# Top-k cross-attention: one more of a chunk's four score marks made by ScalarE instead of VectorE

**Profile.** One profiled execution on the slowest core, in us unless ns is written; L12 is line 12 of the kernel. 1 busy time (PEld: TensorE's weight loads), 2 busy tenths in 40 slices (PEclk: granted clock), 3 DMA queues, 4 the chain that ended last, 5 costly groups with the idle time before them and its releaser, 6 DMA issues. The chain is left out here.

```text
span 3891.2 us, 68356 instructions
## 1 busy us (share of the span) xinstructions
PE 3272.1 (84%) x18661; PEld 1421.2 (37%) x18662; DVE 2802.1 (72%) x9321; ACT 2370.3 (61%) x3825; POOL 209.2 (5%) x691
## 2 busy tenths in 40 slices
PE   6667588887787788849779999999976999999979
PEld 5455233333333333335432322222233333333346
DVE  3435799899999899942268888888865777777731
ACT  1322588788888788821127777777753666666631
POOL 0001000000000000010000000000010000000011
PEclk8657799899999889979979999999987999999989
DMA  4522200000000000000140000000004000000000
GB/s 136 164 74 66 74 9 16 9 9 9 17 9 9 9 9 16 2 33 0 44 138 17 17 17 17 17 17 9 17 1 130 16 16 15 15 15 15 15 1 22
DMA packets 85065, 120.38 MB, mean 31 GB/s; under 512 B 13072, under 2 KB 70426, under 8 KB 84253
## 3 DMA queue, kind: packets, MB, share of 16 engines
q1 hardware_dynamic: 79613, 111.25, 9.4%
q10 hardware_dynamic: 5152, 5.71, 0.5%
HBM read 66.70 MB, written 49.69 MB: 30 GB/s over the span
## 5 line engine op out<-in xcount | busy, mean ns | idle before, releaser
L919 DVE TENSOR_REDUCE part_max<-ps 128x1 f32<-128x1024 f32 (+1 forms) x1024 | 1085.8, 1101 | 217.5 <-PE ps L788 208.6
L887 ACT ACTIVATE work<-ps 128x512 f32<-128x512 f32 (+1 forms) x1856 | 1046.8, 595 | 314.9 <-PE ps L804 268.5
L804 PE MATMUL ps<-q_stack,k_stack 99*128 99x512 bf16 (+1 forms) x1856 | 662.1, 388 | 45.6 <-ACT work L887 30.6
L788 PE MATMUL ps<-k_stack,q_stack 97*128 97x512 bf16 (+1 forms) x2048 | 559.6, 366 | 51.5 <-DMA k_stack<-k_rows 44.2
L1244 ACT ACTIVATE work<-ps 128x512 f32<-128x512 f32 (+1 forms) x832 | 465.5, 601 | 185.7 <-PE ps L1142 184.9
L817 PE MATMUL ps<-work,v_head 128*32 128x512 f32 (+1 forms) x3712 | 536.3, 608 | 0.0
L1139 PE MATMUL ps<-q_stack,k_stack 99*128 99x512 bf16 (+1 forms) x832 | 341.9, 411 | 136.9 <-ACT work L1244 120.1
L1304 DVE MAX8 cand<-hT 128x8 f32<-128x80 f32 (+1 forms) x2560 | 419.7, 227 | 33.8 <-ACT hT L1228 33.0
L1304 DVE MAX8 cand<-scratch 128x8 f32<-128x80 f32 (+1 forms) x2560 | 410.6, 227 | 43.6 <-ACT scratch L1228 34.9
L804 PEld LDWEIGHTS ps<-q_stack,k_stack 99*128 99x128 bf16 (+1 forms) x1856 | 154.7, 97 | 696.8 <-ACT work L887 602.1
L1118 PE MATMUL ps<-k_stack,q_stack 97*128 97x512 bf16 (+1 forms) x1024 | 240.7, 362 | 132.9 <-ACT scratch L1228 55.9
(11 more groups left out here) (181 smaller groups left out, 3234.7 us busy)
## 6 DMA issues: line engine op xcount, KB each, us to landing
q_stack<-q_rows SPq DMA_DIRECT2D x64, 384.0 KB, 3.7
q_rows<-work SPq DMA_DIRECT2D x32, 384.0 KB, 2.5
k_stack<-k_rows SPq DMA_DIRECT2D x32, 384.0 KB, 4.4
k_rows<-work SPq DMA_DIRECT2D x28, 384.0 KB, 2.5
k_stack<-k_rows SPq DMA_DIRECT2D x32, 300.2 KB, 4.1
q_rows<-work SPq DMA_DIRECT2D x32, 256.0 KB, 2.9
k_rows<-work SPq DMA_DIRECT2D x28, 256.0 KB, 2.9
q_stack<-max_T SPq DMA_DIRECT2D x384, 1.0 KB
```

The source lines that it names most:

```text
L788: last = nc.tensor.matmul(ps[:, bank + (k0 - lo) // 512, 0:w], q_stack[0:A_ROWS, e, q:q + P], k_stack[0:A_ROWS, e, k0:k0 + w], start=True, ...
L804: nc.tensor.matmul(out, k_stack[0:B_ROWS, e, u * P:u * P + w], q_stack[0:B_ROWS, e, c * QC:(c + 1) * QC], start=True, stop=True).then_inc( ...
L887: act.activation(probs[0:w, slot_of(e, c, u), :], ps[0:w, bank_of(e, c, u), :], ACT.Exp).then_inc(p_ok, 1)
L919: nc.vector.reduce_max(part_max[:, c % 2, a:a + 1], s, axis=AX.X).then_inc(a_read, 1)
```

**Timings so far.**

| | before |
|---|---|
| median of 3 runs | 3888.73 us |
| profiled execution, time | 3892.69 us |
| profiled execution, span | 3891.2 us |
| TensorE's mean granted clock (share of full) | 0.906 |
| busy, 900 to 1100 us: PE / DVE / ACT | 161.64 / 187.62 / 165.12 us of 200 |

**Reference program.**

```python
scores = jnp.einsum('bqhd,bkhd->bhqk', q, k) / jnp.sqrt(jnp.float32(D)).astype(h.dtype)
top_s, top_i = jax.lax.top_k(scores, TOPK)          # TOPK = 16
attn = jax.nn.softmax(top_s, axis=-1)
vg = jnp.take_along_axis(v_bh[:, :, None, :, :], top_i[..., None], axis=3)
o = jnp.einsum('bhqk,bhqkd->bqhd', attn, vg).reshape(B, L, C)
```

**Patch.** Row 2's mark goes from VectorE to ScalarE, between the exponentials of blocks 6 and 7. GpSimd prepares a third threshold, each in a column of its own, and the semaphore counts follow.

```diff
-        thr_steep = sb("thr_steep", [P, QT // 2])
+        thr_steep = sb("thr_steep", [P, QT])
...
                     def steep(at, i):
                         g = number(at)
                         pool.wait_ge(t_step, 3 * (QT * g + i) + 3)
-                        wait(pool, marks_a, QT // 2 * (g - 1) + i // 2 + 1)
+                        wait(pool, marks_a, 3 * (g - 1) + i)
...
                         if cur:
                             steep(cur, 1)
+                            steep(cur, 2)
...
-                            pe.wait_ge(marks_d, QT // 2 * (g + 1))
-                            pe.wait_ge(marks_a, QT // 2 * (g + 1))
+                            pe.wait_ge(marks_d, g + 1)
+                            pe.wait_ge(marks_a, 3 * (g + 1))
...
-                        wait(act, marks_a if i % 2 else marks_d, QT // 2 * (g - 1) + i // 2 + 1)
+                        wait(act, marks_a if i else marks_d, 3 * (g - 1) + i if i else g)
...
                     def mark(at, i):
                         g = number(at)
-                        act.wait_ge(thr_ok, QT // 2 * g + i // 2 + 1)
+                        act.wait_ge(thr_ok, 3 * g + i)
...
                             prob(p1, 5)
                             prob(p1, 6)
+                        if cur:
+                            mark(cur, 2)
+                        if p1:
                             prob(p1, 7)
...
                                 scan(cur, i, 15, PARTS)
-                                if i % 2:
-                                    mark(cur, i - 1)
+                                if i == 1:
+                                    mark(cur, 0)
```

More of the change, by code:

```diff
@@ L1065, in steep @@
                         pool.wait_ge(t_step, 3 * (QT * g + i) + 3)
-                        wait(pool, marks_a, QT // 2 * (g - 1) + i // 2 + 1)
+                        wait(pool, marks_a, 3 * (g - 1) + i)
                         pool.sem_inc(passed, 1)
-                        nc.gpsimd.tensor_scalar(thr_steep[:, i // 2:i // 2 + 1], tops[:, at[2] % 2, i, TOPK - 1:TOPK], STEEP, None,
+                        nc.gpsimd.tensor_scalar(thr_steep[:, i:i + 1], tops[:, at[2] % 2, i, TOPK - 1:TOPK], STEEP, None,
                                                 ALU.mult).then_inc(thr_ok, 1)
@@ L1233, in mark @@
                         g = number(at)
-                        act.wait_ge(thr_ok, QT // 2 * g + i // 2 + 1)
+                        act.wait_ge(thr_ok, 3 * g + i)
                         wait(act, st_ok, KB * (g - 1))
                         act.activation(marks[:, (at[2] % 2) * QT + i, 0:nk], row_scores[i][:, 0:nk], ACT.Relu,
-                                       bias=thr_steep[:, i // 2:i // 2 + 1], scale=-STEEP).then_inc(marks_a, 1)
+                                       bias=thr_steep[:, i:i + 1], scale=-STEEP).then_inc(marks_a, 1)
                     def prob(at, u):
```

**Estimate beforehand.** The prediction took the loop of ScalarE and TensorE in the top-k stage to set the pace. A mostly hidden ScalarE mark would add 64 x 0.04 = 3 to 64 x 0.14 = 9 us; it forecast 3890 us, between 3862 and 3912.

**Outcome.** The kernel now needs 1.9% more time.

| | before | after |
|---|---|---|
| median | 3894.95 us (4 runs) | 3971.39 us (4 runs, 3966.46 to 3975.32) |
| ratio, 95% interval | | 1.0191 [1.0147, 1.0235] |
| profiled execution: time, span | 3892.69, 3891.2 us | 3970.90, 3969.4 us |
| mean granted clock of TensorE | 0.906 | 0.893 |
| busy, 900 to 1100 us: PE / DVE / ACT | 161.64 / 187.62 / 165.12 us of 200 | 163.57 / 175.14 / 179.30 us of 200 |

The account below looks back on a forecast made before the run.

Parts of the forecast that it names:

- VectorE is busiest in the stage but does not set the pace: Top-k stage: the 67 us of marks taken from VectorE turns into longer waits for ScalarE's copies.
- The new ScalarE mark of 1.65 us falls into a stand-still of 1.51 us: Before each chunk's last exponential: ScalarE's wait for TensorE hides the mark, leaving 0.14 us less about 0.1 us overlap.
- the forecast 0.04 to 0.14 us: Top-k stage: time added per chunk by the mark's unhidden rest, 3 to 9 us over 64 chunks.
- The slower way: Top-k stage: mark delays the last exponential, TensorE idles longer, 38 us plus 9 us; slower by over 1%, chance 0.10.
- The price of a slow turn: Top-k loop of ScalarE and TensorE: a turn with a slow stretch takes 19.36 us against 17.77 us, 1.6 us more.
- 24 such turns: Top-k stage: 24 more turns become slow ones at 1.6 us each, 38 us in all.
- The change acts only in the top-k stage: Whole kernel: only the top-k stage's 64 chunks are affected, for a net 3 to 9 us later.

**Why the prediction was wrong, and where it was right.**

The main cause of the measured outcome is a unit of work that the prediction did not know of. Behind the top-k stage the kernel checks its own selection and recomputes each unit (one head and one chunk of 512 queries) whose check fails. In the traced run of before none failed; in that of after one did, and the stretch from the check to the output projection took 93.37 us instead of 28.71 us, 64.7 of the 78.2 us by which the span grew. With the flags set to 0 the kernel after took 3899.35 us, 0.9998 [0.9982, 1.0013] of before. And the change is not needed for the failing unit: the kernel before, built anew instruction for instruction, recomputed the same unit and took 3965.43 us, within 6 us of the 3971.39 us of after.

Point by point:

- *VectorE is busiest in the stage but does not set the pace.* The outcome was as forecast: it lost a mark of 1.04 us per chunk, and with no unit recomputed the time did not change measurably. The saving turned up as longer waits for ScalarE's copies, 90.0 us between 700 and 1600 us where there had been 47.3 us. That VectorE set no part of the pace is not shown by this, since the same change gave ScalarE a mark, and VectorE was not relieved alone.
- *The new ScalarE mark of 1.65 us falls into a stand-still of 1.51 us, for which ScalarE waits in every chunk, and is hidden almost whole.* Right in the mean. ScalarE's waits for TensorE's transposed blocks fell from 135.4 to 70.5 us in that stretch, about 1.4 us a chunk. The mean distance from one chunk's first mark to the next was (1646.3 - 431.6) / 63 = 19.28 us before and (1653.6 - 433.6) / 63 = 19.37 us after. That is 0.09 us a chunk, in the forecast 0.04 to 0.14 us; but kernels whose stage was that of before showed 19.27 to 19.50 us and the kernel after without recomputation 19.16 us, so a difference of this size is not resolved.
- *The slower way: TensorE idles longer and more turns run at a lower clock, about 3936 us.* Not what happened. The mean granted clock of the whole run fell from 0.906 to 0.893, but between 700 and 1600 us it was 0.91 in both traces, TensorE's busy time in the stage (163.57 us of 200 between 900 and 1100 us, before 161.64) did not fall, and with no unit recomputed the kernel after showed 0.910 for the whole run. The price of a slow turn, 19.36 - 17.77 = 1.6 us, was not the clock's alone either: in the trace of before the turn just ahead of these two, from 1019.14 to 1039.29 us, took 20.15 us at a granted clock of 1.00. The number of 24 such turns came from no row.
- *The change acts only in the top-k stage, so the new time is the old one plus 3 to 9 us: 3890 us, between 3862 and 3912.* This step failed. That the diff touches only this stage is true, but the rest of the kernel was put at no change without a reason: the old time contained a branch on data that was not taken. The missing term is one recomputed unit, 64.7 us here and 63.9 us each where two were made. The program states the branch right behind the stage, and the trace of before shows its mark: 23.88 us of idle TensorE at its skipped loops. (The sum itself, 3888.73 us and 3 to 9 us more, gives 3892 to 3898 us and not 3890; this is small beside the missing term.)

What stays open: why the runs that stand for before never had the unit (13 of them beside the freshly built copy have a median of 3902.50 us) while the copy of the same program has it. Within one build it does not vary from one execution to the next: all four of the copy took 3957 to 3967 us, all 13 of before 3896 to 3916 us. That the flag was absent in the one build with the layer norms' epsilon at 1.2e-6 (3904.47 us) fits a flag that hangs on last bits of the scores, but does not show it; whether the last bits differ by the data or by something that a build brings along was not tried.

**What to carry to other kernels.**

Before a small difference is put down to a diff, cut both traces at the same few instructions and look for lines that only one of them has; here a stage that the diff never touched held 64.7 of 78.2 us. In a kernel with a branch on its data, the time of before is that of one path: name the branch, price both paths, and compare runs that took the same one. An idle gap that comes from the order of the work is a good place for another engine's work, as the mark shows that took the place of a wait of 1.51 us. Relieving the busiest engine need not gain anything: here 0.93 us of the 1.04 us a chunk came back as waits.

**What the runs showed of the hardware.**

Looking through flags that are all 0 costs 23.88 us of an idle TensorE in the trace of before (loads by tile: count, shortest/median/longest ns): each engine loads 16 head flags into registers, at medians of 270 ns (SyncE) to 306 ns (VectorE), and TensorE's idle time over 16 turns makes about 1.5 us a turn. The Trainium skill, "Runtime: NRT & Kernel Launch", section "Instruction fetch mechanics", puts a register load, there one from HBM, at about 200 ns. The flags here are loaded from SBUF, and these loads took a third to a half more, 270 to 306 ns.

```profile
L1465 SPq TENSOR_LOAD <-head_flag x16: 268/270/500, 1684.4 to 1700.7; - x16
...
L1465 DVEq TENSOR_LOAD <-head_flag x16: 304/306/572, 1684.5 to 1705.2; - x16
```

In the recomputed unit TensorE's long waits between its first and last matmul are for VectorE, 23.3 us in four, besides 5.3 us for a mark of ScalarE: one pass of VectorE over a row of 1601 scores took 1.81 to 1.83 us (four for each of four rows). From 1708 to 1774 us of the trace of after TensorE was busy 28.67 us of 66 at a mean granted clock of 0.66.
